# New orders of the four engines' work in the second pass of a linear-attention and FP4 feed-forward kernel

## The diff under test

The calls keep their contents; only their order in the lists of the second pass differs, and the loop over groups is cut at another point (TensorE and ScalarE now have all groups from 1 on in one loop, VectorE has a list of its own for the last group, and GpSimd a last section from `h_in(NT - 3)` on). In VectorE's list `h_max`, `h_scale`, `h_round`, `g_mul` and `h_lo` move against the z and gelu steps. The first group's lists are reordered in the same manner. Cut to the part of a group around `turn_x1` and to the end (ScalarE's part and the first group left out):

```diff
+                at_step(g, 4)
+                gate_up(c, 1)
+                at_step(g, 5)
+                turn_h(a, 0)
+                at_step(g, 6)
+                at_step(g, 7)
+                turn_h(a, 1)
+                gate_up(c, 0)
+                down(a)
+                turn_x1(g, 0)
+                turn_x1(g, 1)
+                gate_up(d, 0)
+                h_proj(g, 0)
+                h_proj(g, 1)
+                gate_up(d, 1)
+                turn_h(b, 0)
+                h_proj(g, 2)
+                h_proj(g, 3)
+                f_step(g, 0)
+                f_step(g, 1)
+                h_proj(g, 4)
+                f_step(g, 2)
+                h_proj(g, 5)
+                h_proj(g, 6)
+                turn_h(b, 1)
                 f_step(g, 3)
                 h_proj(g, 7)
-                q_proj(g + 1, 0)
-                f_step(g, 4)
-                turn_h(c, 0)
-                q_proj(g + 1, 1)
...
-                at_step(g + 1, 3)
-                z_spread(g + 1, 6)
-                turn_h(a + 4, 0)
-                z_spread(g + 1, 7)
-                at_step(g + 1, 4)
-                turn_h(a + 4, 1)
-                at_step(g + 1, 5)
-                at_step(g + 1, 6)
-                at_step(g + 1, 7)
-                gate_up(c + 4, 0)
-                down(a + 4)
-                turn_x1(g + 1, 0)
-                turn_x1(g + 1, 1)
-                gate_up(d + 4, 0)
-                h_proj(g + 1, 0)
-                h_proj(g + 1, 1)
-                gate_up(d + 4, 1)
-                turn_h(b + 4, 0)
-                h_proj(g + 1, 2)
-                h_proj(g + 1, 3)
-                f_step(g + 1, 0)
-                f_step(g + 1, 1)
-                h_proj(g + 1, 4)
-                h_proj(g + 1, 5)
-                turn_h(b + 4, 1)
-                f_step(g + 1, 2)
-                h_proj(g + 1, 6)
-                down(b + 4)
...
-            f_step(NG - 1, 3)
+            down(NT - 3)
             turn_h(NT - 2, 0)
             f_step(NG - 1, 4)
             turn_h(NT - 2, 1)
-            h_proj(NG - 1, 7)
+            f_step(NG - 1, 5)
+            down(NT - 2)
             turn_h(NT - 1, 0)
-            down(NT - 2)
-            f_step(NG - 1, 5)
+            f_step(NG - 1, 6)
             turn_h(NT - 1, 1)
-            f_step(NG - 1, 6)
+            f_step(NG - 1, 7)
             down(NT - 1)
-            f_step(NG - 1, 7)
         @block.scalar
...
+                h_max(b)
+                z_lo(g, 6)
+                z_lo(g, 7)
+                gate_mul(c, 1)
+                h_scale(b)
+                h_lo(a, 0)
+                ln1_add(g, 0)
+                g_mul(d - 4)
+                ln1_stats(g, 0)
+                ln1_add(g, 1)
+                h_lo(a, 1)
+                ln1_stats(g, 1)
+                gate_mul(c, 0)
+                ln1_norm(g)
+                xT_half(g, 0, "x1T", "x1Th", "x1Tl")
+                xT_half(g, 1, "x1T", "x1Th", "x1Tl")
+                h_round(b)
+                gate_mul(d, 0)
+                h_max(c)
+                gelu_lo(g, 0)
...
-                gate_mul(c + 4, 1)
-                h_scale(b + 4)
-                h_lo(a + 4, 1)
-                ln1_add(g + 1, 0)
-                ln1_stats(g + 1, 0)
-                ln1_add(g + 1, 1)
-                ln1_stats(g + 1, 1)
-                gate_mul(c + 4, 0)
-                ln1_norm(g + 1)
-                xT_half(g + 1, 0, "x1T", "x1Th", "x1Tl")
-                xT_half(g + 1, 1, "x1T", "x1Th", "x1Tl")
-                h_round(b + 4)
-                gate_mul(d + 4, 0)
-                h_max(c + 4)
-                gelu_lo(g + 1, 0)
-                gelu_lo(g + 1, 1)
-                h_scale(c + 4)
-                gate_mul(d + 4, 1)
-                gelu_lo(g + 1, 2)
-                gelu_lo(g + 1, 3)
-                h_lo(b + 4, 0)
-                h_max(d + 4)
-                h_scale(d + 4)
-                gelu_lo(g + 1, 4)
-                h_lo(b + 4, 1)
...
+            h_round(NT - 2)
+            gelu_lo(NG - 1, 5)
+            h_lo(NT - 3, 1)
             h_round(NT - 1)
+            h_lo(NT - 2, 0)
             g_mul(NT - 3)
-            gelu_lo(NG - 1, 5)
-            h_lo(NT - 2, 0)
+            h_lo(NT - 2, 1)
             gelu_lo(NG - 1, 6)
-            h_lo(NT - 2, 1)
             gelu_lo(NG - 1, 7)
+            g_mul(NT - 2)
             h_lo(NT - 1, 0)
-            g_mul(NT - 2)
+            last_sum(0)
             h_lo(NT - 1, 1)
-            last_sum(0)
-            g_mul(NT - 1)
             last_sum(1)
             last_rows(0)
+            g_mul(NT - 1)
             last_rows(1)
             last_rows(2)
             last_rows(3)
...
             for g in range(1, NG - 1):
                 a, b, c, d = 4 * g, 4 * g + 1, 4 * g + 2, 4 * g + 3
+                h_in(b)
+                ln1_rstd(g, 0)
+                ln1_rstd(g, 1)
+                h_out(b)
+                final_mul(g - 1)
+                final_add(g - 1)
+                h_in(c)
                 x1_residual(g)
+                h_in(d)
+                h_out(c)
                 x_in(g + 1, 0)
                 x_out(g + 1, 0)
                 x_in(g + 1, 1)
                 h_out(d)
+                x_plus_bo(g + 1)
                 x_out(g + 1, 1)
-                x_plus_bo(g + 1)
                 ln_rstd("lnb", g)
                 h_in(a + 4)
+                x2_affine(g)
                 h_out(a + 4)
-                x2_affine(g)
-                ln1_rstd(g + 1, 0)
-                ln1_rstd(g + 1, 1)
-                h_in(b + 4)
-                h_out(b + 4)
-                final_mul(g)
-                final_add(g)
-                h_in(c + 4)
-                h_in(d + 4)
-                h_out(c + 4)
+            h_in(NT - 3)
+            ln1_rstd(NG - 1, 0)
+            ln1_rstd(NG - 1, 1)
+            final_mul(NG - 2)
+            h_out(NT - 3)
+            final_add(NG - 2)
+            h_in(NT - 2)
+            h_in(NT - 1)
             last_scale(0)
+            h_out(NT - 2)
             h_out(NT - 1)
+            x1_residual(NG - 1)
             last_scale(1)
-            x1_residual(NG - 1)
             last_scale(2)
             last_rstd(0)
+            last_rstd(1)
             last_scale(3)
```

More of the change, by code:

```diff
@@ L919, in _ @@
             at_step(0, 3)
+            at_step(0, 4)
             z_spread(0, 6)
+            z_spread(0, 7)
+            at_step(0, 5)
+            gate_up(2, 1)
             turn_h(0, 0)
[L922 to L925, removed]
             at_step(0, 6)
             at_step(0, 7)
+            turn_h(0, 1)
             gate_up(2, 0)
@@ L937, in _ @@
             h_proj(0, 2)
+            f_step(0, 0)
             h_proj(0, 3)
-            f_step(0, 0)
+            h_proj(0, 4)
             f_step(0, 1)
-            h_proj(0, 4)
             h_proj(0, 5)
-            turn_h(1, 1)
             f_step(0, 2)
             h_proj(0, 6)
-            down(1)
+            turn_h(1, 1)
+            h_proj(0, 7)
             f_step(0, 3)
[L948 to L1011, removed]
@@ L1012, in _ @@
-            for g in range(1, NG - 1):
-                a, b, c, d = 4 * g, 4 * g + 1, 4 * g + 2, 4 * g + 3
+            for g in range(1, NG - 0):
+                a, b, c, d = 4 * g, 4 * g + 1, 4 * g + 2, 4 * g + 3
+                q_proj(g, 0)
+                f_step(g - 1, 4)
+                f_step(g - 1, 5)
+                q_proj(g, 1)
+                turn_h(c - 4, 0)
+                down(b - 4)
+                q_proj(g, 2)
+                q_proj(g, 3)
+                turn_h(c - 4, 1)
+                f_step(g - 1, 6)
+                f_step(g - 1, 7)
+                turn_xq(g, 0)
+                q_proj(g, 4)
+                q_proj(g, 5)
+                gate_up(a, 1)
+                q_proj(g, 6)
+                q_proj(g, 7)
+                turn_h(d - 4, 0)
+                gate_up(a, 0)
+                den_sums(g)
+                gate_up(b, 0)
+                down(c - 4)
+                z_spread(g, 0)
+                z_spread(g, 1)
+                gate_up(b, 1)
+                turn_h(d - 4, 1)
+                z_spread(g, 2)
+                at_step(g, 0)
+                z_spread(g, 3)
+                at_step(g, 1)
+                down(d - 4)
+                z_spread(g, 4)
+                turn_xq(g, 1)
+                z_spread(g, 5)
+                at_step(g, 2)
+                at_step(g, 3)
+                z_spread(g, 6)
+                z_spread(g, 7)
+                at_step(g, 4)
[23 more added lines that the diff above has]
+                turn_h(b, 1)
@@ L1030, in _ @@
[L1030 to L1044, removed]
@@ L1376, in _ @@
             q_exp(0, 0)
+            q_exp(0, 1)
             x_abs(0, 0)
-            q_exp(0, 1)
             q_exp(0, 2)
+            m_hi(NB - 1, 0)
             q_exp(0, 3)
-            m_hi(NB - 1, 0)
+            x_abs(0, 1)
             xq_hi(0, 0)
@@ L1403, in _ @@
             z_hi(0, 5)
+            h_abs(0)
```

(273 more changed lines are left out.)

357 lines of the change are left out of this document (24 added, 333 removed).

## What the kernel has to compute

```python
b, s = (src.shape[0], src.shape[1])
q = (src @ Wq + bq).reshape(b, s, H, DH)
...
Q = jax.nn.elu(q) + 1.0
K = jax.nn.elu(k) + 1.0
KV = jnp.einsum('bshd,bshm->bhdm', K, v)
Z = 1.0 / (jnp.einsum('bshd,bhd->bsh', Q, K.sum(axis=1)) + EPS)
o = jnp.einsum('bshd,bhdm,bsh->bshm', Q, KV, Z).reshape(b, s, H * DH)
attn_out = o @ Wo + bo
x = _layer_norm(src + attn_out, g1, be1)
y = jax.nn.gelu(x @ W1 + b1, approximate=False) @ W2 + b2
return _layer_norm(x + y, g2, be2)
...
gate = fp4_linear(x, w_gate)
y = fp4_linear(x, w_up)
h = jax.nn.silu(gate) * y
return fp4_linear(h, w_down)
...
xn = _layernorm(x, axis=-1)
s = _L0_attn_ref(xn, ...)
g = _silu(_L0_ffn_ref(xn, L0_ffn_w_gate, L0_ffn_w_up, L0_ffn_w_down))
x = x + s * g
```

## Baseline

| what | value |
|---|---|
| time, median of 3 runs | 1671.41 us (1671.28 to 1671.78) |
| the profiled execution's own time | 1668.97 us |
| its span | 1667.2 us |
| TensorE (PE) busy | 1640.6 us, 98% |
| VectorE (DVE) busy | 1300.8 us, 78% |
| ScalarE (ACT) busy | 978.6 us, 59% |
| GpSimd (POOL) busy | 784.1 us, 47% |
| PE's share of the chain of waits that ended last | 69% |
| PE busy between 700 and 764 us | 63.97 of 64.00 us |

### Its profile

One profiled execution on the slowest core, in us unless ns is written; L12 is line 12 of the kernel. 1 busy time (PEld: TensorE's weight loads), 2 busy tenths in 40 slices (PEclk: granted clock), 3 DMA queues, 4 the chain that ended last, 5 costly groups with the idle time before them and its releaser, 6 DMA issues.

```text
span 1667.2 us, 30550 instructions
## 1 busy us (share of the span) xinstructions
PE 1640.6 (98%) x11105; PEld 1467.2 (88%) x11105; DVE 1300.8 (78%) x2571; ACT 978.6 (59%) x1770; POOL 784.1 (47%) x750
## 2 busy tenths in 40 slices
PE   7999999999999999999999999999999999999997
PEld 6878888888899998989999999989899999999897
DVE  6685664555879797888879897979787887979796
ACT  6665666655464656565655656465656565564644
POOL 4564443434234445444453535444544446353447
PEclk9999999999999999999999999999999999999999
DMA  7322323331300101021010102010101111010100
GB/s 229 122 88 85 102 77 117 109 101 72 117 2 1 52 1 51 3 103 51 2 52 1 51 2 105 2 51 2 51 13 40 65 42 51 1 52 1 52 1 26
DMA packets 69987, 89.36 MB, mean 54 GB/s; under 512 B 8384, under 2 KB 54604, under 8 KB 68815
## 3 DMA queue, kind: packets, MB, share of 16 engines
q1 hardware_dynamic: 69838, 87.42, 16.0%
HBM read 53.30 MB, written 34.10 MB: 52 GB/s over the span
## 4 chain that ended last, share of the span: by engine, by line
PE 69%; DVE 2%; POOL 1%; ACT 0%; issue 0%; POOLq 0%; DVEq 0%
PE QH L81 7%; PE AC L81 7%; PE AC L83 7%; PE AC L82 7%; PE QH L83 7%; PE QH L82 7%; PE GU L81 5%; PE GU L83 5%; PE GU L82 5%; PE TT L821 3%; PE QH L715 2%; PE DN L700 2%; PE DN L81 2%; PE DN L82 2%; PE DN L83 2%; DVE x L1860 1%
## 5 line engine op out<-in xcount | busy, mean ns | idle before, releaser
L1217 ACT ACTIVATE rh<-QH 128x512 fp32r<-128x512 f32 x256 | 149.2, 597 | 82.5 <-DVE QH L1933 77.7
L81 PE MATMUL GU<-wgh,xqh 128*128 128x352 f32 x512 | 169.8, 332 | 0.9 <-DVE hb L1768 0.4
L82 PE MATMUL GU<-wgl,xqh 128*128 128x352 f32 x512 | 165.1, 322 | 0.0
L83 PE MATMUL GU<-wgh,xql 128*128 128x352 f32 x512 | 165.0, 322 | 0.0
L2428 POOL TENSOR_TENSOR hb<-hb,rs_h 128x704 f32<-128x704 f32 x64 | 89.0, 1391 | 158.0 <-DVE rs_h L1775 158.0
L1264 ACT ACTIVATE hb<-GU 128x352 f32<-128x352 f32 x128 | 59.4, 464 | 175.5 <-PE GU L83 173.8
L1948 DVE TENSOR_TENSOR rl<-QH,rh 128x512 fp32r<-128x512 f32 x128 | 86.9, 689 | 87.0 <-ACT rh L1217 85.7
L81 PE MATMUL AC<-Mh,rh 128*128 128x256 f32 x512 | 145.7, 285 | 0.1
L81 PE MATMUL AC<-w2h,rh 128*128 128x256 f32 x512 | 144.5, 282 | 0.0
L82 PE MATMUL AC<-w2l,rh 128*128 128x256 f32 x512 | 142.8, 279 | 0.0
L83 PE MATMUL AC<-w2h,rl 128*128 128x256 f32 x512 | 142.8, 279 | 0.0
(11 more groups left out here) (244 smaller groups left out, 5695.2 us busy)
## 6 DMA issues: line engine op xcount, KB each, us to landing
xa<-in_L_attn_src SPq DMA_DIRECT2D x16, 512.0 KB, 4.2
xt_scratch<-xth SPq DMA_DIRECT2D x32, 256.0 KB, 2.8
xt_scratch<-xtl SPq DMA_DIRECT2D x32, 256.0 KB, 3.0
xb<-in_L_attn_src SPq DMA_DIRECT2D x16, 512.0 KB, 4.2
xnTh<-xt_scratch SPq DMA_DIRECT2D x32, 256.0 KB, 4.7
xnTl<-xt_scratch SPq DMA_DIRECT2D x32, 256.0 KB, 5.4
out<-x SPq DMA_DIRECT2D x15, 512.0 KB, 6.6
m_scratch<-mh SPq DMA_DIRECT2D x16, 256.0 KB, 2.4
```

The source lines that it names most:

```text
L81: e.matmul(outp, lh, rh, start=start, stop=False, skip_group_check=check)
L82: e.matmul(outp, lh, rl, start=False, stop=False, skip_group_check=check)
L83: return e.matmul(outp, ll, rh, start=False, stop=stop, skip_group_check=check)
L1217: e.activation(RH[j % 4][:], src, ACT.Copy).then_inc(S[sem], 1)
```

## Expected

The prediction took TensorE to set the time where the change acts, with GpSimd's work near the end also counted: 1671.4 - 1.5 (middle groups) - 2.5 (end) = 1667.4 us, range 1661 to 1673.

## On the chip

Run time stayed within half a per cent, down by 0.4%.

The changed kernel takes 1663.62 us (median of 5 runs, 1663.14 to 1665.04), the kernel before in the same comparison 1671.28 us (1668.34 to 1671.78): 7.7 us less, ratio 0.996, 95% interval 0.9946 to 0.9975. The profiled executions differ by less, 1661.3 us of span against 1667.2 us, that is 5.9 us. The five runs of the kernel before scatter by 3.4 us, and in two later sets, of 26 and 21 runs, its medians were 1668.96 and 1669.73 us. Against these the changed kernel, which was not run again, is 5.3 and 6.1 us faster, so 7.7 us is probably a little too much.

What follows compares the result with a forecast made beforehand.

Steps and rivals of the forecast that it cites:

- TensorE sets the time, and the change can give back only waits: Whole second pass: no matmul is taken away, so only waits, 2.4 us and 1.4 us near the end, can come back.
- The turn of x1: Middle groups: more time for VectorE's layer norm before the second turn gains 0 to 0.3 us a group, some 1.5 us.
- The end: Last group: GpSimd's first scaling, 3.4 us, goes before the quantised tile into idle time; 2.5 us counted as gain.
- TensorE gets the last tile's h earlier: Near the end: the scaling put first gives TensorE this h sooner, removing most of its 1.2 us wait.
- The other side: Each of 15 groups: late VectorE rounding and maxima delay h, a turn waits 0.5 us, 1676.4 us; slower given 0.15.

## Looking back

### Why the prediction was right in direction and how it missed

**The main cause.** The kernel is faster since three stretches of the second pass became shorter, each by an amount that the profile's list of waits hardly shows. The measured gain is 7.7 us; the profiled executions explain 5.9 us: 1.4 us in the first group, 2.5 us in the 15 intervals between groups (77.2 to 77.05 us each), 2.0 us behind the last turn of x1. (The second part depends on the execution of the old order: where only the last group was changed, the unchanged intervals averaged 77.13 us, which would make it 1.2 us.) With only the last group in the new order the stretch behind that turn fell from 45.38 to 43.38 us; with everything from group 2 on the time fell by 3.7 us, and the first group's part was missing.

Where the three parts lie is thus shown; why the intervals are shorter is shown only in part. TensorE does the same 564 matmuls in an interval in both orders. Counted from start to start over the 15 intervals, the turns of h and of the quantised x take 6.2 us less in the new order, `q_proj` 2.7 us less and attention 2.6 us less; `gate_up` takes 4.3 us more, `z_spread` 4.2 us more, and the rest 0.4 us more. So the 2.5 us are the small difference of larger shifts, and no run separates them. One isolated move comes to the same interval: with the second turn of h of a group's first tile taken out of a row of short attention matmuls and put behind it, and VectorE's low part of it moved to match, most intervals were 77.02 to 77.09 us and the kernel took 1667.10 instead of 1669.73 us. But the full change does not get there in the same way. Its 24 attention matmuls in a row, in a middle group:

```profile
986.14 0.28 PE L81 MATMUL AC<-Mh,rh 128*128 128x256 f32 x1
...
988.85 0.28 PE L83 MATMUL AC<-Mh,rl 128*128 128x256 f32 x1
988.97 0.39 PE L715 MATMUL QH<-zd,sel 128*128 128x512 f32 x1
```

They start 0.118 us apart, the slower of two paces that the old order shows, and so do nearly all attention matmuls of its intervals (93 of 96). What attention gains there is that its rows are broken less: one distance of over 0.13 us between neighbours in a group instead of three.

**"TensorE sets the time, and the change can give back only waits": TensorE does set it, but not only waits came back.** TensorE's recorded waits from 620 us on grew from 3.8 to 6.2 us while the kernel became faster; its busy time fell by 5.4 us, though it does the same matmuls. How long matmuls that are shown as busy take depends on the order: in the old one the same 36 matmuls behind a turn of h took about 4.32 us in 13 of 15 groups and 4.16 us in the other two, with no idle time in any row. Such differences are seen in the start-to-start times of like matmuls, or in the interval from group to group.

**The turn of x1, "0 to 0.3 us a group, some 1.5 us": mis-sized, and its place was wrong.** The forecast took the wait at the second turn of x1 for the place where something could be won, and then expected the extra turn in front of it to cancel against the later statistics. That cancelling is what happened: the second turn started 0.79 us behind the first and now starts 0.77 us behind it, and with only these two calls moved it stayed at 0.78 to 0.79 us. The 0.17 us of an interval came from elsewhere, from the shifts told above. So the term was 2.5 us instead of 1.5 us, and that the two are near each other is luck. Against it stands a new wait, at the second `gate_up` of a group's second tile, of 3.1 us in 13 pieces.

**The end, "GpSimd's first scaling goes into its idle time, 2.5 us": the size was nearly right (2.0 us), the mechanism is the smaller part.** That GpSimd's queue was the end of the old kernel was read rightly: the chain that ended last ran on it from 1642.28 us on. But a second path, through TensorE's last matmul and VectorE's sum and statistics behind it, was only a little shorter. With this one call moved, the stretch became 0.4 us longer: the scaling waited for VectorE's product until 18.8 us behind the last turn of x1, overlapped the rounding and pushed the quantised tile back by 2.8 us. With ScalarE's tanh and VectorE's product of that tile moved too, 0.6 us of the 2.0 were won. In both kernels the chain had gone over to that second path. The other 1.4 us need the rest of the last group's new order: 0.8 us of them lie ahead of the last matmul (at 37.19 us there, at 36.41 us in the new order) and 0.6 us behind it. What the trace shows of it is TensorE's order: its last product stands behind the last feed-forward step, so that sums and statistics of the last rows are done while it runs. The chain after, from the last matmul (start, duration, what):

```profile
1654.38 0.39 ACT Gb L1203
1654.80 0.42 DVE Gb L1671
...
1656.40 0.95 DVE x L1747
1657.37 0.83 DVE x L1749
1658.20 0.41 DVE x L1747
1658.63 0.49 DVE x L1749
```

Before, a sum, two statistics and a root came between the last matmul and these rows: 8.1 us to the end of the span, now 7.0. How the 1.4 us divide among the calls was not taken apart.

**"TensorE gets the last tile's h earlier, which removes most of its 1.2 us wait": this step failed.** In the old kernel the wait was not for GpSimd. The row of this wait names VectorE's low part of h as its releaser, and that call stands in VectorE's list behind the rounding of the last tile, which took 2.6 us and waited 1.3 us for ScalarE ahead of that. With the scaling moved alone, TensorE waited 2.1 us for GpSimd instead, since the scaling then delayed the quantised tile; with its inputs moved too, the wait was 1.1 us and VectorE's again. In the new order it is gone; which call removed it was not separated.

**The first group: left out.** The forecast spoke of middle groups and the end alone. The first group up to its turn of x1 went from 51.43 to 50.06 us, and was 51.54 us where the first two groups kept the old order and all others had the new one. About half lies ahead of the first `z_spread`, where the halves of the last maps no longer alternate with single query blocks, and half behind it. This 1.4 us and 1.0 us more in the intervals, less 0.5 us at the end, make the 5.9 us of the profiles out of the 4.0 us of the forecast. The remaining 1.8 us up to the 7.7 us of the medians lie in no place of the traces. They are about what the five runs of the old kernel lay above its later medians (1668.96 us of 26 runs and 1669.73 us of 21), so they are probably scatter and not the change.

**The other side, "h comes late and a turn waits 0.5 us a group, 1676.4 us": did not come.** No turn of h is in the list of waits after. Waits of that kind can come, though: with one `q_elu` moved ahead on VectorE alone TensorE waited at a turn of h (4.0 us in 13 pieces) and at `q_proj` (7.7 us), each group took about 1.5 us more, and the kernel 1692.4 us.

### What to carry to other kernels

In a kernel that one engine keeps busy for 98%, measure the interval between like instructions of two passes of the loop, not the list of waits: 0.17 us an interval made 2.5 us here, and no row called it a wait. When an isolated move gives the same interval as the full change, compare the pace inside it too before calling the move the cause. A call in one engine's list is only as good as the other engines' lists allow: a pair of calls that stands side by side in the faster order cost 23 us when one engine was given it alone, so moves have to be made, and tested, in matched sets. For an idle hole near the end, ask first what the call that is to fill it waits for, and then what the filler overlaps with.

### What the runs showed of the hardware

**One loop, two lengths, in one execution.** With the old order the interval was 77.2 us in most groups and 77.05 us in some, and which groups were which differed between kernels with the same order there: a row of 36 attention matmuls was fast in two of 15 groups of the profiled kernel before, and in 8 of 14 where only the last group was changed. These matmuls of 256 columns started 0.113 us apart in the fast rows and 0.118 us apart in the slow ones. The pace is not the whole interval: one group with a fast row still took 77.30 us, and in the new order nearly all attention matmuls have the slower pace in intervals of 77.05 us. The Trainium skill, "TensorE: Matmul & The Clock Gate", section "Wait — 56ns, not 53.3ns?", gives columns by 2.4 GHz and about 2.5 ns for matmuls in a row, an estimate of 109 ns for 256 columns; both paces here are above it. Why there are two stays open.

**A dip of the granted clock moves the whole second pass.** In the stretch from 40 to 60 us, inside the first pass, the kernel before and the kernel with only the last group changed (columns: length; busy time with the number of instructions for PE, PEld, DVE, ACT and POOL; mean granted clock; DMA share; GB/s):

```profile
40.00:60.00 20.00, 20.00 (x101) 16.96 (x100) 11.83 (x22) 11.08 (x19) 9.22 (x10) 0.91 0.32 108
```

```profile
40.00:60.00 20.00, 20.00 (x107) 17.09 (x107) 12.72 (x24) 12.35 (x21) 10.66 (x11) 1.00 0.40 131
```

With a mean clock of 0.91 there TensorE did 101 matmuls, at 1.00 it did 107, and the second pass began at 412.06 us against 410.28 us, by code that is the same. A mean of 0.91 over 20 us is some 3.5 us at the lower of the two levels, 1.2 GHz, by estimate, which would cost half of that, about the 1.8 us of the difference. TensorE had no idle time in the 8 us before 40 us in either. The kernel with the scaling alone moved showed a second such dip between 425 and 445 us:

```profile
425.00:445.00 20.00, 18.11 (x143) 15.99 (x142) 15.70 (x34) 8.68 (x17) 2.11 (x2) 0.91 0.59 182
```

Its first group took 52.87 us instead of 51.4 to 51.6. The profiled execution of the full change holds one dip, in the same stretch as the kernel before (101 matmuls at a mean clock of 0.91), so the 5.9 us between the two are free of it. So dips that cost 1 to 2 us each come and go between executions of like code. They are not the whole scatter: the kernel with the scaling and its inputs moved had no dip from 40 to 60 us and began its second pass at 411.25 us. The mean granted clock of a whole run goes with its time: of 26 runs of the kernel before, the two at 0.999 took 1665.4 and 1666.0 us and the one at 0.995 took 1671.5 us. A difference of 2 us between two medians therefore has to be read from stretches that hold no dip.

**VectorE and GpSimd hold each other up in SBUF.** Two roundings of VectorE, each with two operands of 128 x 704 in SBUF, and GpSimd's first product of the scaling, in the kernel with the scaling alone moved:

```profile
1641.19 0.88 DVE L1778 SCALAR_TENSOR_TENSOR hb<-hc,hb 128x704 f32<-128x704 f32 x1
1641.35 1.33 POOL L2497 TENSOR_TENSOR XN<-Gb,v_be 128x256 f32<-128x256 f32 x1 [1.66 <-DVE Gb L1817]
1642.11 1.32 DVE L1780 SCALAR_TENSOR_TENSOR hb<-hc,hb 128x704 f32<-128x704 f32 x1
```

The first rounding began ahead of the product and took 0.88 us, and the product took 1.33 us instead of 0.74; the second began while that product ran and took 1.32 us. So the one that came second was the one held up. The Trainium skill, "SBUF — State Buffer", section "SBUF: two separate sides", says that a VectorE instruction with two SBUF inputs and a GpSimd instruction that reads SBUF share one pair of ports, which the first holds for its whole instruction. These rows agree. Over the whole kernel the new order made VectorE busy 8.9 us less, but no run here shows that TensorE gained from that.
